# Four staging buffers, GpSimd for base-row low halves and reordered small work in the first attention of an eight-core decoder kernel

### Which function is being tuned?

```python
def _L0_attn_ref(x, w_attn, w_proj, adapter_wte, gating):
    qkv = jnp.einsum('btc,oc->bto', x, w_attn)          # T = 512, C = 1024, 32 heads of 32
    ...
    q = _apply_rope(q, cos, sin)
    k = _apply_rope(k, cos, sin)
    scores = jnp.einsum('bhqd,bhkd->bhqk', q, k) / jnp.sqrt(hd)
    scores = jnp.where(causal, scores, -jnp.inf)
    attn = jax.nn.softmax(scores, axis=-1)
    y = jnp.einsum('bhqk,bhkd->bhqd', attn, v)
    ...                                                 # ak, av: keys and values of a prefix of 10 rows
    ascores = gating[0] * jax.nn.softmax(jnp.einsum('bhqd,xhkd->bhqk', q, ak) / jnp.sqrt(C))
    y = y + jnp.einsum('bhqk,xhkd->bhqd', ascores, av)
    return jnp.einsum('btc,oc->bto', y, w_proj)
def _L0_xattn_ref(x1, x2, ...):                          # x2: the context, 1024 x 1024
    return jnp.matmul(fake_quant(x1), fake_quant(x2))
def _L0_ffn_ref(x, W_base, b_base, ...):
    y = jnp.einsum('bth,oh->bto', x, W_base) + b_base
    ...
```

### Which lines change?

The 16 pieces pass through 4 staging buffers (the two new ones lie in unused columns of the weight tiles), and all after the second are prepared at two to a round in rounds 1 to 7 (before: pieces 2 and 3 in round 1 besides, the last in round 6); each is loaded 11 slots ahead of its preparation. The base rows pass through 4 buffers; the low halves of the first six rows are made by GpSimd in two operations (scale, subtract), those of the last two by VectorE. The column sums of the context are split over five slots. GpSimd's prefix operations stand behind the rope of the round's last tile, and VectorE's low half of the prefix probabilities ahead of `normalise`.

```diff
-        STAGING = 2
-        p_st = (m.xo[:, :], m.xoT[:, :, :].rearrange("p k t -> p (k t)"))
-        BASES = 3
-        b_st = (*p_st, r[:, :, :].rearrange("p t n -> p (t n)"))
+        STAGING, EARLY = 4, 2
+        spare = lambda a: a[:, :, :].rearrange("p k n -> p (k n)")[:, 2 * KT * QKV:].bitcast(F32)
+        p_st = (m.xo[:, :], m.xoT[:, :, :].rearrange("p k t -> p (k t)"), spare(m.wb_h), spare(m.wb_l))
+        BASES = 4
+        b_st = (*p_st[0:2], m.kvw[:, :, :].rearrange("p k n -> p (k n)"), r[:, :, :].rearrange("p t n -> p (t n)"))
...
-        LOADS = 4
+        LOADS = 11
...
-        AT_FIRST = 4
-        PREP_AT = {12: ((0, 0), (0, 1)), 13: ((1, 0), (1, 1)), 18: ((2, 0),), 19: ((2, 1),), 21: ((3, 0),), 22: ((3, 1),)} | \
-            {ROUND * (1 + n // 2) + ((12, 13), (14, 16))[n % 2][h]: ((n + AT_FIRST, h),)
-             for n in range(PIECES - AT_FIRST) for h in range(2)}
-        LOAD_AT = {s + LOADS: n + STAGING for s, parts in PREP_AT.items() for n, h in parts if h and n + STAGING < PIECES}
+        PREP_AT = {12: ((0, 0), (0, 1)), 13: ((1, 0), (1, 1))} | \
+            {ROUND * (1 + n // 2) + ((12, 13), (14, 16))[n % 2][h]: ((n + EARLY, h),)
+             for n in range(PIECES - EARLY) for h in range(2)}
+        LOAD_AT = {s - LOADS: n for s, parts in PREP_AT.items() for n, h in parts if h == 0 and n >= EARLY}
...
-        BASE_LOAD_AT = dict(zip((114, 118, 131, 134, 138, 142, 146, 149), range(KT)))
+        BASE_LOAD_AT = dict(zip((114, 118, 126, 132, 135, 139, 143, 147), range(KT)))
...
-        COLS_AT = {NG * ROUND: 0, NG * ROUND + 4: 1}
+        POOL_BASES = 6
+        SUMS_AT = {NG * ROUND + at: part for at, part in
+                   ((1, (0, 0, 2)), (2, (0, 2, 5)), (3, (0, 5, KT)), (5, (1, 0, 4)), (7, (1, 4, KT)))}
+        COLS_AT = {NG * ROUND + 3: 0, NG * ROUND + 8: 1}
...
@@ load_piece, load_base (sync) @@
-                    if n >= STAGING:
-                        sp.wait_ge(p_done, 2 * (n - STAGING + 1))
+                    wait(sp, p_done, 2 * (n - STAGING + 1))
...
-                    elif n == 2:
+                    elif n == BASES - 1:
                         sp.wait_ge(qkt_ready, 2 * NG)
-                    else:
+                    elif n >= BASES:
                         sp.wait_ge(b_done, 2 * (n - BASES + 1))
...
@@ slots (tensor) @@
+                    if s in SUMS_AT:
+                        context_sums(*SUMS_AT[s])
                     for part in qk_part(s):
...
-                    if s in COLS_AT:
-                        context_sums(COLS_AT[s])
...
@@ slots (vector) @@
-                    if s - 1 in BASE_AT:
+                    if s - 1 in BASE_AT and BASE_AT[s - 1][0] >= POOL_BASES:
                         base_piece(*BASE_AT[s - 1])
...
@@ gpsimd @@
+                def base_piece(n, h):
+                    rows = b_st[n % BASES][:, h * HALF:(h + 1) * HALF]
+                    at = (slice(None), n, slice(h * HALF, (h + 1) * HALF))
+                    pool.wait_ge(b_hi, 2 * n + h + 1)
+                    pool.tensor_scalar(rows, rows, WS, 0.0, ALU.mult, ALU.add).then_inc(b_scaled, 1)
+                    pool.wait_ge(b_scaled, 2 * n + h + 1)
+                    pool.tensor_tensor(m.wb_l[at], rows, m.wb_h[at], ALU.subtract).then_inc(b_done, 1)
...
-                    if lg is not None and at == PREFIX_AT[1] + 1:
-                        prefix_parts(lg)
+                    if s and at == 0 and s // ROUND <= NG:
+                        prefix_parts(s // ROUND - 1)
...
+                    if s in BASE_AT and BASE_AT[s][0] < POOL_BASES:
+                        base_piece(*BASE_AT[s])
```

More of the change, by code:

```diff
@@ L141, in stage_attention0 @@
         b_in, b_hi, b_done = [sem(f"b_in{n}") for n in range(BASES)], sem("b_hi"), sem("b_done")
+        b_scaled, b_last = sem("b_scaled"), sem("b_last")
         pre_done, xT_hi, xT_lo, w_hi, w_first, w_scaled, w_lo = \
@@ L280, in _ @@
                     load_w(1, n)
-                for n in range(STAGING):
+                for n in range(EARLY):
                     load_piece(n)
@@ L415, in turn_prefix_probs, with context_sums @@
                     mm.then_inc(at_ready, 1)
-                def context_sums(h):
-                    if h:
+                def context_sums(h, first, end):
+                    if first == 0 and h:
                         pe.wait_ge(qkt_lo, 2 * NG)
-                    else:
+                    elif first == 0:
                         pe.wait_ge(ones_done, 1)
@@ L423, in context_sums @@
                         pe.wait_ge(z_sum, NG)
-                    for k in range(KT):
+                    for k in range(first, end):
                         mm = pe.matmul(LIN[h][:, :], m.ones[:, :], m.qb[:, k, h * HALF:(h + 1) * HALF],
                                        start=(k == 0), stop=(k == KT - 1))
-                    mm.then_inc(col_ready, 1)
+                    if end == KT:
+                        mm.then_inc(col_ready, 1)
                 def project_out(n, k):
@@ L569, in _ @@
                         base_piece(*BASE_AT[s])
-                    if s - 2 in COLS_AT:
-                        h = COLS_AT[s - 2]
+                    if s in COLS_AT:
+                        h = COLS_AT[s]
                         act.wait_ge(col_ready, h + 1)
@@ L659, in base_piece @@
                     dve.wait_ge(b_hi, 2 * n + h + 1)
-                    split_lo(dve, m.wb_l[:, n, cols], b_st[n % BASES][:, cols], WS, m.wb_h[:, n, cols]).then_inc(b_done, 1)
+                    split_lo(dve, m.wb_l[:, n, cols], b_st[n % BASES][:, cols], WS, m.wb_h[:, n, cols]).then_inc(b_last, 1)
                 for n in range(len(XT)):
@@ L694, in _ @@
                         peaks(u)
+                    if (g := attending(s, PT_AT + 1)) is not None:
+                        dve.wait_ge(at_hi, g + 1)
+                        split_lo(dve, apT_l[0:GP, g % 2, :, :], LIN[0][0:GP, :].rearrange("p (w n) -> p w n", w=TT), 1.0,
+                                 apT_h[0:GP, g % 2, :, :]).then_inc(at_lo, 1)
                     if j == 3 and (w := window(s, 2)) is not None:
@@ L703, in _ @@
                         prefix_values(g)
[L704 to L708, removed]
                     if j == 2 and (w := window(s, 3)) is not None:
```

### What does the profiler show before the change?

How to read it: one execution, slowest core, us unless ns; L and a number is a source line. 1 busy time by engine, 2 the same in 40 slices (tenths; PEclk the granted TensorE clock), 3 DMA queues, 4 the chain that set the end, 5 groups by cost and what they waited for, 6 DMA issues and landing times. The chain is left out here.

```text
span 593.3 us, 12932 instructions; the slowest of 8 cores (576.6 to 593.3 us)
## 1 busy us (share of the span) xinstructions
PE 514.3 (87%) x4919; PEld 319.3 (54%) x4926; DVE 426.6 (72%) x832; ACT 326.9 (55%) x686; POOL 249.8 (42%) x326
## 2 busy tenths in 40 slices
PE   3869799999999999987888999989968996898972
PEld 1444456566665556553434455555866774894430
DVE  3757768787878787868657788686448895875665
ACT  3558569686868686757425212331239992766120
POOL 2475667778787775220000021123427850405200
PEclk9998889999999999998899899999998998889977
DMA  8863977999898968967915070000299903449300
GB/s 210 260 170 92 201 172 154 162 189 182 155 196 149 207 106 152 205 136 152 165 53 156 0 284 2 1 0 1 68 359 301 316 25 127 186 187 202 83 0 36
DMA packets 101694, 86.08 MB, mean 145 GB/s; under 512 B 90240, under 2 KB 91776, under 8 KB 100096
## 3 DMA queue, kind: packets, MB, share of 16 engines
q1 hardware_dynamic: 98976, 72.28, 51.4%
q0 software_dynamic: 2464, 12.85, 8.6%
q10 hardware_dynamic: 192, 0.13, 0.1%
HBM read 66.10 MB, written 0.52 MB: 112 GB/s over the span
## 5 line engine op out<-in xcount | busy, mean ns | idle before, releaser
L325 PE MATMUL bank<-wb_h,xT 128*128 128x384 f16 x512 | 150.3, 339 | 11.5 <-DVE wb_l L76 9.6
L546 ACT ACTIVATE a_probs<-bank,a_nmax 128x128 f16<-128x128 f32 (+3 forms) x128 | 68.5, 535 | 37.3 <-DVE a_nmax L588 28.4
L325 PE MATMUL bank<-wb_l,xT 128*128 128x384 f16 x256 | 86.9, 339 | 0.0
L588 DVE TENSOR_REDUCE a_nmax<-bank 128x2 f32<-128x256 f32 (+3 forms) x64 | 52.5, 821 | 42.2 <-PE bank L374 41.8
L325 PEld LDWEIGHTS bank<-wb_h,xT 128*128 128x128 f16 x512 | 51.3, 100 | 43.0 <-DVE wb_l L76 11.6
L547 ACT ACTIVATE bank<-bank,a_nmax 128x128 f32<-128x128 f32 (+3 forms) x128 | 65.2, 509 | 0.0
L754 POOL TENSOR_TENSOR a_t<-a_qk,a_cos 128x256 f32<-128x256 f32 x32 | 25.6, 801 | 66.9 <-ACT a_qk L501 51.0
L76 DVE SCALAR_TENSOR_TENSOR a_probs<-bank,a_probs 128x256 f16<-128x256 f32 (+3 forms) x64 | 52.1, 815 | 0.6 <-ACT bank L547 0.6
L300 PE MATMUL bank<-a_v_h,a_probsT 128*128 128x33 f16 x320 | 37.9, 180 | 8.5 <-DMA a_probsT<-a_probs 7.3
L843 POOL TENSOR_TENSOR de_rstd<-de_ve,de_half 128x1 f32<-128x1 f32 x12 | 6.6, 552 | 86.8 <-DVE de_ve L824 86.8
L736 POOL TENSOR_TENSOR wb_l<-x,wb_h 128x768 f16<-128x768 f32 x24 | 39.8, 1657 | 2.0
(11 more groups left out here) (326 smaller groups left out, 1470.9 us busy)
## 6 DMA issues: line engine op xcount, KB each, us to landing
x<-in_w_attn POOLq DMA_DIRECT2D x24, 384.0 KB, 5.0
s<-in_w_q SPq DMA_DIRECT2D x1, 4096.0 KB, 14.1
l_s<-in_w_xq SPq DMA_DIRECT2D x4, 1024.0 KB, 10.3
l_s<-in_w_o SPq DMA_DIRECT2D x1, 4096.0 KB, 18.8
s<-in_w_xk SPq DMA_DIRECT2D x1, 4096.0 KB, 26.6
l_s<-in_ctxT SPq DMA_DIRECT2D x1, 4096.0 KB, 14.5
x<-in_w_attn SPq DMA_DIRECT2D x8, 384.0 KB, 7.4
l_s<-in_ctx_rows SPq DMA_DIRECT2D x1, 3072.0 KB, 9.8
```

The lines of the kernel that those rows point to most:

```text
L325: mm = pe.matmul(LIN[i % 2][:, 0:QKV], m.xT[:, i, k, int(p == 2), :], (w_l if p == 1 else w_h)[:, lg % 2, k, :], start=(n == 0), stop=(n = ...
L546: act.activation(probs[:, u % RING, 0:n], SC[u % 4][:, 0:n], ACT.Exp, bias=shift).then_inc(exp_hi, 1)
L588: dve.tensor_reduce(nmax[:, u % RING:u % RING + 2], pair(u)[:, :, 0:key_len(u)], AX.X, ALU.max, negate=True).then_inc(peaked, 1)
```

### How long did it take before?

| stretch | PE | DVE | ACT | POOL | clock | DMA |
|---|---|---|---|---|---|---|
| 20 to 60 | 32.31 | 27.05 | 24.96 | 25.83 | 0.91 | 0.66 |
| 60 to 100 | 34.64 | 28.62 | 26.84 | 25.97 | 0.91 | 0.81 |
| 100 to 140 | 38.67 | 33.38 | 31.58 | 31.84 | 1.00 | 1.02 |
| 140 to 180 | 38.41 | 30.85 | 29.49 | 32.19 | 1.00 | 0.90 |
| 180 to 220 | 37.59 | 31.66 | 31.79 | 29.35 | 1.00 | 0.85 |
| 220 to 260 | 38.86 | 28.89 | 27.21 | 17.81 | 1.00 | 0.88 |
| 260 to 280 | 13.73 | 16.60 | 14.42 | 0.00 | 0.91 | 0.64 |
| 280 to 300 | 17.55 | 12.49 | 8.29 | 0.00 | 0.91 | 0.87 |

### What was predicted before the run?

TensorE was taken to bound most of the first attention stage, standing because of work around pieces and base rows. Gains of 8.5 and 4 us less 1 made 11.5 us, so 581.3 us, range 573 to 590.

### Did it help?

The edit hardly moved the run time (+0.46%).

The kernel after took 594.58 us (median of 20 runs, 591.26 to 600.63), the kernel before 592.72 us over as many runs beside it: the ratio is 1.0046, 95% interval [1.0025, 1.0068]. The forecast was 581.3 us, range 573 to 590. The change made the kernel slower by about half a per cent.

The account below looks back on a forecast made before the run.

Parts of the forecast that it names:

- Early stalls: Early rounds, first attention stage: waits for context pieces go with four buffers and loads eleven slots ahead; 8.5 us gained.
- The ceiling of 14 us: Two early stretches: TensorE's 3.40 and 4.17 us standing, plus about 3.3 us each lost to the low granted clock.
- The share of 60%: Early rounds: part of the 14 us counted as gained, 8.5 us, since the softmax chain takes over part.
- The later rounds: Last round before the tail, TensorE busy 97%: four more half pieces, 2.7 us of VectorE work; 1 us lost.
- "tenths" for the prefix work: Attention stage: sums in parts and prefix work behind the rope shift only tenths.
- The tail: 260 to 300 us: twelve of sixteen low halves leave VectorE for idle GpSimd; about 4 us of idle and clock gained.
- The way to the other side: Round seven's pieces and slow GpSimd halves delay tail and buffers, early waits move to VectorE; costs 6 us; no own chance.

### Why was the prediction wrong?

Two things made the outcome, 2 us slower where 11.5 us faster was forecast.

The larger: the gains were not there. With the two small reorderings taken out of the kernel after, the rest of the change measured 0.9991 [0.9959, 1.0023] of the time before, some 0.5 us of the 11.5. The four staging buffers with their schedule, alone, measured 0.9981 [0.994, 1.0022], 1.1 us where the forecast counted 8.5 gained and 1 lost.

The other, which set the sign: two small reorderings cost more than all else gave. These are GpSimd's operations on the attention prefix, moved behind the rope, and VectorE's low half of the prefix probabilities, moved ahead of the normalising. Taken out, they bring the kernel after from 1.0046 [1.0025, 1.0068] to the 0.9991, 3.3 us. Put alone on the kernel before they measured 1.0104 [1.0031, 1.0177] (1.0078 by the medians of all executions). That they cost is shown both ways; how they cost it is shown only in part.

- **Early stalls (forecast 8.5 us gained): seen rightly, sized from one core, and taken as a gain for the whole kernel.** ScalarE's waits for piece transfers went, and the granted clock of the two early stretches of the slowest core rose from 0.67 and 0.66 to 1.00. But the forecast took the stalls of the slowest core, whose round 1 was 38.5 us; the mean of the eight was 35.2 (32.5 to 38.5), and it fell by 4.8 to 30.4. In the second stretch, 70 to 80 us, four of the other seven cores had the full clock already before the change. The ceiling of 14 us also counted the low clock over all of both stretches, though TensorE was busy only 6.60 and 7.98 of 10 us in them and its standing still was counted beside it. The share of 60% that was taken of it had no row behind it.
- **Why they went was wrong too.** With four buffers and the old schedule no piece was waited for, and yet round 1 took 35.8 us: the stall had moved to the transposing transfers of the probabilities. Round 1 became short only with the new schedule, which takes two pieces out of it and loads the others earlier.
- **The later rounds (forecast 1 us lost): the step that was missing.** Round 7 lost 1.2 us (28.7 to 29.9), near the forecast by luck: the forecast counted VectorE's work, but what grew was TensorE's wait for transposing transfers, from 0.14 to 1.18 us (with the staging alone to 0.40, and 0.77 for GpSimd's rope besides). These transfers landed in 4.76 us instead of 3.67 (median), in 4.88 with the staging alone and in 3.8 with all but the staging, so the two extra pieces did it and not the earlier base load. Rounds 2 to 6 lost 3.2 us more (151.2 to 154.4), of which the forecast said nothing; with the staging alone they lost 2.4. Over rounds 2 to 7 TensorE's waits for transposing transfers rose from 0.59 to 3.01 us in the profiled executions, and with the staging alone to 2.39. The rounds 3 to 5 of before took the same 29.9 us in 17 of 24 cases. That this common length is a chain without slack is a reading of it, not tested.
- **The reorderings (forecast "tenths" for the prefix work, no term for VectorE's low half): mis-sized by an order.** Alone, the prefix operations behind the rope measured 1.0113 [1.0069, 1.0157]. They let GpSimd start its 1.64 us weight subtraction 0.04 us ahead of VectorE's sum of two operands in the state buffer (SBUF), and the sum took 1.74 instead of 0.29 us; TensorE then stood 1.23 us on all eight cores in round 4. The seen parts, 1.2 us in round 4, 0.6 in round 5 and 1.8 in round 1, do not add up to some 6.7 us. Alone, VectorE's earlier low half measured 1.0085 [1.0048, 1.0121]: it waits 0.48 us for ScalarE and puts the next peaks 0.56 us back, and even the fastest core took 0.4 us longer in rounds 4, 5 and 7.
- **What of this the whole change has.** With both moves on the kernel before, the collision in round 4 is gone (TensorE's wait 0.29 to 0.35 us) and the time is 1.0104 all the same. In the kernel after one core of eight has it in full. What the whole change has is a collision in the tail: the same sum takes 1.29 us beside a GpSimd base half, and TensorE stands 1.54 us on six of eight cores (1.2 us, mean of all). With the low half back at its old place that wait is nil, so some 1.2 us of waiting are seen beside the 3.3. The rest stays open, and so does why the two moves together cost no more than one: with the low half back and the prefix move kept, the kernel after measured 1.0005 [0.9968, 1.0043], not told apart from either side.
- **The tail (forecast 4 us gained): VectorE was relieved, TensorE was not.** VectorE's busy time in the tail fell from 28.5 to 22.3 us (mean of cores), but TensorE's waits stayed, 7.84 and 7.74 us: those for VectorE's `a_qkT_l` and `a_probs` went (3.6 to 0.4 us), those for transposing transfers, for ScalarE's prefix probabilities and for the sum `a_y` rose (1.7 to 5.4). The tail became 1.5 us shorter in the profiled execution, and whether that is worth anything in the whole time was not resolved: the kernel after with base rows, their loads and the sums as before measured 1.0017 [0.9979, 1.0055].
- **The way to the other side** was named as a delay in round 7, slow GpSimd halves, and early waits that move to VectorE. Its sign was right, its place mostly not: with the old schedule the early waits moved to the transposing transfers, and most of what the later rounds lost lies in rounds 2 to 6.

The Trainium skill, page "SBUF — State Buffer", section "Who interferes with whom", says that a VectorE `tensor_tensor` with both inputs in SBUF contends with GpSimd's reads, and that the order of issue decides which of the two is blocked. The trace agrees: the sum took 1.74 us when it started 0.04 us behind GpSimd's subtraction and 0.29 us when it started 0.07 us ahead of it.

### What carries over to other kernels?

A stall removed early is a gain only if what was stalled does not stand again later: follow the stalled engine's successors, here the transposing transfers, before a ceiling is turned into a gain. Take the size of a stall from the mean of the cores, and expect extra loads in a full round to come back as later landing of the small transfers beside them. An instruction moved by tenths of a microsecond on GpSimd is not small if VectorE has an operation on two SBUF operands beside it: look at which of the two starts first, and look again in the whole change, as other moves shift that order. Undo each part of a change by itself, however small: here the parts without a price set the sign.

### What did the runs show of the hardware?

- A VectorE sum of 128x128 float32 with both operands and the result in SBUF took 0.29 us when it started 0.07 us ahead of a GpSimd subtraction, and 1.74 us when that subtraction, of 1.64 us, had started 0.04 us before it. When the sum went first, the subtraction took 1.72 us. In the tail the sum took 1.29 us beside a GpSimd subtraction of 1.15 us. A VectorE operation with one operand in a PSUM bank (`a_qkT_l`) took 0.69 us beside the subtraction and 0.68 us behind it.
- GpSimd needs 0.62 and 1.16 us for the two steps of a 128x512 low half that VectorE makes in 0.68 us in one.
- The median transposing transfer of round 7 landed in 3.67 us before, in 4.88 us with two more 512 KB piece loads in the round's slots (staging alone), and in 4.76 us with the earlier base load besides (the whole change). With the earlier base load and no more pieces it landed in 3.8 us.
